# A two-layer graph network on one core: the convolutions' bias terms in PSUM, PSUM rings of three, and a ring of seven for the running sums

## The chip, the cores and the metric

The kernel runs on one core of one Trainium2 chip. The metric is the device time of one execution in microseconds (us). Before the change it was 2677.77 us, the median of three runs (2676.6 to 2678.57).

The engines are named as in the profile: PE (TensorE, matrix products and transposes), DVE (VectorE), ACT (ScalarE), POOL (GpSimd) and SP (SyncE). Here POOL issues all indirect transfers (gathers and scatters by a column of row numbers), and SP issues the plain loads and stores.

## The reference

The inputs are 50,000 nodes with 128 features, 25,000 edges sorted by target node, 128 features for each edge and one of 8 types for each edge. Cut to what matters:

```python
h = relu(layernorm(x))
h = relu(h@sw1 + segsum(xw1[type, src], dst) + h) + b1   # relational layer 1
x = x + (h@sw2 + segsum(xw2[type, src], dst) + b2)       # relational layer 2
h = relu(layernorm(x))
def conv(h, W, b):                    # three of these, layers 3, 4, 5
    agg = segsum(h[src] + edge, dst)
    return (agg @ W + b) * isd        # isd = max(indegree, 1) ** -0.5
h = relu(conv(h, W0, b0) + h)
h = relu(conv(h, W1, b1) + h)
x = x + conv(h, W2, b2)
```

A node without incoming edges has agg = 0 and isd = 1, so its value after a convolution needs no gather: it is relu(h + b).

## The kernel before

Five stages run one after the other, each a block of its own with a barrier behind it: the dense part with the index tables, the relational layers 1 and 2, and the convolutions 3, 4 and 5. The change touches only the function `conv`, which builds the last three.

A convolution works on 196 tiles of 128 sorted edges, in the steps of a software pipeline; seven tiles (U) make a half, and the buffers in SBUF hold two halves (RING = 14). Each engine runs one long, fixed list of instructions, written out in a loop over t, in which a step works on tile t minus its skew. For tile n:

- POOL (line 1043 in convolution 3, line 1047 in 4 and 5) gathers the 128 source rows into `state[:, n]`, with a column of row numbers from SBUF. Before it, it waits until the transposes of tile n - 14 are done. In convolution 5 POOL also scatters finished tile n - 8 to the result (line 1053), one scatter between two gathers.
- PE transposes the gathered rows and the edge features into one PSUM bank `t_ps` (lines 1164 and 1166), a ring of PS = 4 banks.
- DVE scans along the sorted edges (line 1111) and leaves running sums in `agg_t`, a ring of 4 in SBUF. The scan reads `joins` (SBUF, bytes) and `t_ps` (PSUM).
- PE multiplies `agg_t` by the weights into `p_ps` (line 1173), also a ring of 4 banks. The two rings fill all eight PSUM banks.
- ACT writes `shift` = bias times isd, one 128-column piece for each tile, into SBUF (line 1144), up to two halves ahead.
- DVE adds `shift` to the loaded residual `res`, a half at a time, 896 columns (line 1119, "the fold"). Both operands lie in SBUF.
- DVE forms out = `p_ps` * isd + `res` (line 1129): one operand in PSUM, one in SBUF.
- In convolutions 3 and 4, for the gathered rows that stand for nodes without incoming edges, DVE adds the bias to a half of `state` (line 1136, "the local addition": both operands in SBUF), and ACT applies relu to the half of `out_h` (line 1149) and of `state` (line 1152).

SP loads edges, residuals and, in convolution 3, `joins`, a half at a time, and stores the finished half of `out_h`. Its code isn't changed. There is no scheduler: the order on every engine is that of the loop, and semaphores with counts do the waiting.

Two instructions of the dense stage come up in the prediction: line 400 adds a bias in SBUF to a product in PSUM, and line 414 adds two operands in SBUF, both with 512 columns, while POOL issues scatters (line 602).

## Time and profile before

| | before |
|---|---|
| device time, median of 3 | 2677.77 us |
| profiled execution: device time | 2679.91 us |
| profiled execution: span | 2678.2 us |
| mean granted TensorE clock | 0.807 |
| POOL busy | 1991.7 us, 74% of the span |
| PE busy | 1846.9 us, 69% |
| DVE busy | 1722.4 us, 64% |
| ACT busy | 1185.3 us, 44% |
| gathers of convolution 3 run from / to | 1567.4 / 1837.2 us |
| gathers of convolution 4 run from / to | 1847.6 / 2127.9 us |
| gathers and scatters of convolution 5 run from / to | 2138.1 / 2671.8 us |

The busy shares are means over five stages with different limits, so the rows further down are taken stage by stage. A row of the timeline gives the start of an instruction, its duration, its engine and line, what it writes and reads, and in brackets how long the engine was idle before it and what it had waited for. "issue" there is idle time in which the engine waited for nothing that the profile shows. Durations of groups are in ns.

### The profile page before, as it was taken

What the parts mean: (1) busy time and instruction counts of PE and PEld (TensorE: products, weight loads), DVE (VectorE), ACT (ScalarE), POOL (GpSimd) and SP (SyncE); (2) the same over time, 40 slices, a digit from 0 to 9 for tenths busy, and PEclk for the clock granted to TensorE, in tenths of its full rate; (3) what the DMA queues carried; (4) which work ended last, traced back from release to release, by engine and by line L of the source; (5) the groups of instructions that cost most, each with busy time, mean ns of one, the idle gap of its engine ahead of it and who ended that gap; (6) DMA issues with size and microseconds to landing.
All of it is one profiled execution on the core that took longest, in us unless ns stands there. A gap on an engine that the chain in (4) does not pass through costs nothing. (4 is left out here: it accounts for less than half of the span.)

```text
span 2678.2 us, 48188 instructions
## 1 busy us (share of the span) xinstructions
PE 1846.9 (69%) x9807; PEld 1542.2 (58%) x9807; DVE 1722.4 (64%) x6274; ACT 1185.3 (44%) x3751; POOL 1991.7 (74%) x1974
## 2 busy tenths in 40 slices
PE   5776889269888887999999956555656544444343
PEld 4665677257777775888888845554555432323232
DVE  6886999446666665898998966666666633333332
ACT  6887999311111112777887834443334411010100
POOL 7777777767777775777777757776777677777777
PEclk9999999689999998999999976766666655555555
DMA  9999888334444433445544446665455432222221
GB/s 219 265 263 219 298 302 298 113 115 136 130 133 134 130 126 106 133 155 162 162 155 150 153 152 204 204 204 157 148 157 163 143 87 77 77 77 77 76 77 49
DMA packets 268515, 414.01 MB, mean 155 GB/s; under 512 B 53504, under 2 KB 141342, under 8 KB 268372
## 3 DMA queue, kind: packets, MB, share of 16 engines
q1 hardware_dynamic: 200226, 324.80, 39.0%
q0 software_dynamic: 62784, 85.13, 12.2%
q10 hardware_dynamic: 5362, 2.57, 0.5%
q14 instruction: 102, 0.84, 0.1%
q8 instruction: 41, 0.67, 0.1%
HBM read 250.01 MB, written 180.46 MB: 161 GB/s over the span
## 5 line engine op out<-in xcount | busy, mean ns | idle before, releaser
L946 PE MATMUL r_y_ps<-w,r_ht_masked 128*128 128x256 f32 x3136 | 751.6, 383 | 0.0
L1164 PE MATMUL c_t_ps<-ident,state 128*128 128x128 f32 x588 | 250.2, 425 | 556.4 <-DMA state<-h_table,slot_idx 433.1
L1111 DVE TENSOR_TENSOR_SCAN c_agg_t<-joins,c_agg_t,c_t_ps 128x128 f32<-128x128 uint8 x585 | 277.9, 475 | 525.8 <-PE c_t_ps L1166 520.8
L946 PEld LDWEIGHTS r_y_ps<-w,r_ht_masked 128*128 128x128 f32 x3136 | 572.5, 193 | 63.1 <-issue 0.2
L1047 POOL DMA_INDIRECT state<-h_table,slot_idx x392 | 421.1, 1074 | 139.4 <-issue 93.3
L1164 PEld LDWEIGHTS c_t_ps<-ident,state 128*128 128x128 f32 x588 | 113.1, 192 | 643.7 <-DMA state<-h_table,slot_idx 509.0
L1144 ACT ACTIVATE c_shift<-gb,isd_col 128x128 f32<-128x128 f32 x588 | 179.9, 386 | 447.1 <-DVE c_res L1119 437.5
L1173 PE MATMUL c_p_ps<-gw,c_agg_t 128*128 128x128 f32 x1176 | 344.6, 394 | 6.1 <-DVE c_out_h L1129 6.0
L889 ACT ACTIVATE r_odd<-r_y_ps,odd_col 128x128 f32<-128x128 f32 x392 | 143.9, 367 | 416.8 <-PE r_y_ps L946 415.1
L1173 PEld LDWEIGHTS c_p_ps<-gw,c_agg_t 128*128 128x128 f32 x1176 | 293.9, 307 | 12.2 <-DVE c_agg_t L1111 8.5
L778 DVE SCALAR_TENSOR_TENSOR r_msg<-r_a_ps,join_col,r_msg 128x128 f32<-128x128 f32 x390 | 136.1, 349 | 224.6 <-PE r_a_ps L939 220.0
L1043 POOL DMA_INDIRECT state<-h_table,state_idx x196 | 210.4, 1074 | 82.3 <-issue 42.1
L1053 POOL DMA_INDIRECT result<-c_out_h,end_idx x196 | 213.8, 1091 | 60.2 <-issue 51.1
L609 POOL DMA_INDIRECT state_idx<-row_of_node,src_c x196 | 199.2, 1016 | 68.2 <-issue 58.0
L602 POOL DMA_INDIRECT row_of_node<-slot_ids,end_idx x196 | 198.6, 1013 | 62.1 <-issue 43.9
L710 POOL DMA_INDIRECT r_src_h<-p_table,r_idx_now x196 | 187.0, 954 | 75.1 <-issue 55.5
L710 POOL DMA_INDIRECT r_src_h<-h_table,r_idx_now x196 | 185.5, 947 | 72.0 <-issue 53.7
L712 POOL DMA_INDIRECT r_dst_row<-in_x,r_idx_now x196 | 187.5, 957 | 59.8 <-issue 53.7
L1166 PE MATMUL c_t_ps<-ident,c_edge 128*128 128x128 f32 x588 | 231.2, 393 | 0.0
L712 POOL DMA_INDIRECT r_dst_row<-p_table,r_idx_now x196 | 185.4, 946 | 59.8 <-issue 49.1
L1129 DVE SCALAR_TENSOR_TENSOR c_out_h<-c_p_ps,isd_col,c_res 128x128 f32<-128x128 f32 x588 | 192.0, 327 | 0.4
L1149 ACT ACTIVATE c_out_h<-c_out_h 128x896 f32<-128x896 f32 x56 | 53.3, 951 | 286.3 <-DVE c_out_h L1129 286.3
(117 smaller groups left out, 4019.8 us busy)
## 6 DMA issues: line engine op xcount, KB each, us to landing
h_table<-h_ring SPq DMA_DIRECT2D x196, 256.0 KB, 4.5
c_edge<-in_edge SPq DMA_DIRECT2D x84, 448.0 KB
x_ring<-in_x SPq DMA_DIRECT2D x98, 256.0 KB
p_table<-p_out_ring SPq DMA_DIRECT2D x98, 256.0 KB
result<-res_ring SPq DMA_DIRECT2D x98, 256.0 KB
r_pair_bc<-pairs SPq DMA_DIRECT2D x56, 448.0 KB
c_res<-h_table SPq DMA_DIRECT2D x56, 448.0 KB
h_table<-c_out_h SPq DMA_DIRECT2D x56, 448.0 KB
```

The costliest lines, as they stand in the source:

```text
L602: pool.indirect_dma_start(self.row_of_node[:, :], bass.IndirectOffsetOnAxis(ap=self.end_idx[:, n:n + 1], axis=0), slot_ids[:, n:n + 1], No ...
L609: pool.indirect_dma_start(self.state_idx[:, n:n + 1], None, self.row_of_node[:, :], bass.IndirectOffsetOnAxis(ap=src_c[:, n:n + 1], axis=0 ...
L710: pool.indirect_dma_start(src_h[:, j, :], None, src_table[:, :], bass.IndirectOffsetOnAxis(ap=idx_now[:, j, 0:1], axis=0)).then_inc(src_go ...
L712: pool.indirect_dma_start(dst_row[:, j, :], None, dst_table[:, :], bass.IndirectOffsetOnAxis(ap=idx_now[:, j, 1:2], axis=0)).then_inc(dst_ ...
L946: last = nc.tensor.matmul(y_ps[s][:, 0:2 * P], ht_masked[:, (j - Y) % 7, q, :], w[:, 2 * q:2 * q + 2, :].rearrange("c r o -> c (r o)"), st ...
L1043: pool.indirect_dma_start(state[:, n, :], None, source[:, :], bass.IndirectOffsetOnAxis(ap=idx[:, n:n + 1], axis=0)).then_inc(gathered[n % ...
L1047: pool.indirect_dma_start(state[:, n, :], None, source[:, :], bass.IndirectOffsetOnAxis(ap=idx[:, n:n + 1], axis=0), bounds_check=EP - 1, ...
L1053: pool.indirect_dma_start(self.out[:, :], bass.IndirectOffsetOnAxis(ap=self.end_idx[:, n:n + 1], axis=0), out_h[:, n % RING, :], None, bou ...
L1111: nc.vector.tensor_tensor_scan(along(agg_t[:, s, :], n), along(self.joins[:, n * P:(n + 1) * P], n), along(t_ps[s][:, 0:P], n), agg_t[:, p ...
L1164: nc.tensor.matmul(t_ps[s][:, 0:P], state[:, n, :], self.ident[:, :], start=True, stop=False, is_transpose=True)
L1166: nc.tensor.matmul(t_ps[s][:, 0:P], edge[:, r, :], self.ident[:, :], start=False, stop=True, is_transpose=True).then_inc(t_done, 1)
L1173: nc.tensor.matmul(p_ps[s][:, 0:P], agg_t[:, s, :], w[:, :], start=True, stop=True).then_inc(p_done, 1)
```

## The change

PS goes from 4 to 3, so `t_ps` and `p_ps` use six PSUM banks. The two banks that are free take two new buffers: `shift_ps`, four pieces of 128 columns, and `bias_ps`, one copy of the bias. ACT now writes the pieces of `shift` into PSUM, and, once for each of convolutions 3 and 4, the bias. A bank holds four pieces and a half has seven tiles, so the fold is split into a part of 4 tiles (512 columns) and a part of 3 (384 columns); ACT may write a part only when DVE has folded the part before it, and starts a tile's piece three steps later than before. The local addition reads the bias from PSUM. `agg_t` gets a ring of 7 instead of 4. The lines of `conv` move down by 7 to 12 in the changed kernel (the scan to 1118, the fold to 1127, the output to 1138, the local addition to 1146, the pieces to 1156).

```diff
--- before.py
+++ after.py
@@ -38,7 +38,8 @@
 NP = DGROUPS * DG * P
 PAD_NODE = N
 GROUPS = TILES // U
-PS = 4
+PS = 3
+PART = 4
 PUT = 8
 HALF = TILES // 2
 SKIP = float(1 << 20)
@@ -985,11 +986,12 @@
             state = self.state
             edge = sb("edge", [P, RING, P])
             res = sb("res", [P, RING, P])
-            shift = sb("shift", [P, RING, P])
-            agg_t = sb("agg_t", [P, PS, P])
+            agg_t = sb("agg_t", [P, U, P])
             out_h = sb("out_h", [P, RING, P])
             t_ps = [ctx.enter_context(nc.psum_tensor(f"c{layer}_t_ps{i}", [P, 512], F32)) for i in range(PS)]
             p_ps = [ctx.enter_context(nc.psum_tensor(f"c{layer}_p_ps{i}", [P, 512], F32)) for i in range(PS)]
+            shift_ps = ctx.enter_context(nc.psum_tensor(f"c{layer}_shift_ps", [P, PART, P], F32))
+            bias_ps = ctx.enter_context(nc.psum_tensor(f"c{layer}_bias_ps", [P, 512], F32))
...
@@ -1012,7 +1015,7 @@
             residual = {3: self.h2_table[NP:NP + EP, :], 4: self.h3_table, 5: self.x2_slots}[layer]
             w, bias = self.gw[layer - 3], self.gb[layer - 3]
 
-            T, SCAN, W, OUT = 3, 4, 6, 8
+            T, SCAN, SHIFT, W, OUT = 3, 4, 3, 6, 8
             FOLD = OUT - 1
             DRAIN = OUT + U + 2
 
@@ -1024,6 +1027,10 @@
 
                 n = at(t, skew)
                 return n // U if n is not None and n % U == 0 else None
+
+            def part_of(n):
+
+                return 2 * (n // U) + (n % U >= PART)
 
             def half(t, g):
@@ -1100,28 +1107,30 @@
                 for t in range(TILES + DRAIN):
                     n = at(t, SCAN)
                     if n is not None:
-                        s, prev = n % PS, (n - 1) % PS
+                        s, a, prev = n % PS, n % U, (n - 1) % U
 
                         end = P - 1 if (n - 1) % 2 == 0 else 0
                         v.wait_ge(t_done, n + 1)
                         if layer == 3:
                             v.wait_ge(joins_loaded[n // U % 2], 16 * (n // RING) + 16)
-                        wait_for(v, p_done, n - PS + 1)
+                        wait_for(v, p_done, n - U + 1)
                         wait_for(v, agg_set, n)
-                        nc.vector.tensor_tensor_scan(along(agg_t[:, s, :], n), along(self.joins[:, n * P:(n + 1) * P], n),
+                        nc.vector.tensor_tensor_scan(along(agg_t[:, a, :], n), along(self.joins[:, n * P:(n + 1) * P], n),
                                                      along(t_ps[s][:, 0:P], n), agg_t[:, prev, end:end + 1] if n else 0.0,
                                                      ALU.mult, ALU.add).then_inc(agg_set, 1)
-                    g = half_at(t, FOLD)
-                    if g is not None:
-
-                        v.wait_ge(res_loaded[g % 2], 16 * (g // 2) + 16)
-                        v.wait_ge(shift_set, U * g + U)
-                        nc.vector.tensor_tensor(half(res, g), half(res, g), half(shift, g), ALU.add).then_inc(res_set, 1)
+                    n = at(t, FOLD)
+                    if n is not None and n % U in (0, PART):
+
+                        r, size = n % RING, PART if n % U == 0 else U - PART
+                        v.wait_ge(res_loaded[n // U % 2], 16 * (n // RING) + 16)
+                        v.wait_ge(shift_set, n + size)
+                        nc.vector.tensor_tensor(res[:, r:r + size, :], res[:, r:r + size, :], shift_ps[:, 0:size, :],
+                                                ALU.add).then_inc(res_set, 1)
                     n = at(t, OUT)
                     if n is not None:
                         s, r = n % PS, n % RING
                         v.wait_ge(p_done, n + 1)
-                        v.wait_ge(res_set, n // U + 1)
+                        v.wait_ge(res_set, part_of(n) + 1)
                         if last_layer:
                             wait_for(v, scattered[r], 16 * (n // RING))
                         else:
@@ -1132,16 +1141,19 @@
                     if g is not None and not last_layer:
 
                         v.wait_ge(t_done, U * g + U)
+                        v.wait_ge(bias_kept, 1)
                         own = state[:, U * g:U * g + U, :]
-                        nc.vector.tensor_tensor(own, own, bias[:, None, :].broadcast_to([P, U, P]), ALU.add).then_inc(local_set, 1)
+                        nc.vector.tensor_tensor(own, own, bias_ps[:, None, 0:P].broadcast_to([P, U, P]), ALU.add).then_inc(local_set, 1)
 
             @block.scalar
             def _(act):
+                if not last_layer:
+                    nc.scalar.activation(bias_ps[:, 0:P], bias[:, :], ACT.Copy).then_inc(bias_kept, 1)
                 for t in range(TILES + DRAIN):
-                    n = at(t, 0)
-                    if n is not None:
-                        wait_for(act, res_set, n // U - 1)
-                        nc.scalar.activation(shift[:, n % RING, :], bias[:, :], ACT.Copy,
+                    n = at(t, SHIFT)
+                    if n is not None:
+                        wait_for(act, res_set, part_of(n))
+                        nc.scalar.activation(shift_ps[:, n % U % PART, :], bias[:, :], ACT.Copy,
                                              scale=self.isd_col[:, n:n + 1]).then_inc(shift_set, 1)
                     g = half_at(t, OUT + U)
                     if g is not None and not last_layer:
@@ -1170,7 +1182,7 @@
                         s = n % PS
                         pe.wait_ge(agg_set, n + 1)
                         wait_for(pe, out_set, n - PS + 1)
-                        nc.tensor.matmul(p_ps[s][:, 0:P], agg_t[:, s, :], w[:, :], start=True, stop=True).then_inc(p_done, 1)
+                        nc.tensor.matmul(p_ps[s][:, 0:P], agg_t[:, n % U, :], w[:, :], start=True, stop=True).then_inc(p_done, 1)
```

The order of DVE's instructions in convolution 3, kernel before, around the second fold; the scan is printed there as SCALAR_TENSOR_TENSOR with `joins` as operand, and buffer numbers are kept.

```order
L1111 SCALAR_TENSOR_TENSOR c3_agg_t<-joins,c3_agg_t,c3_t_ps2 128x128
L1119 TENSOR_TENSOR c3_res<-c3_res,c3_shift 128x896
L1129 SCALAR_TENSOR_TENSOR c3_out_h<-c3_p_ps2,isd_col,c3_res 128x128
L1111 SCALAR_TENSOR_TENSOR c3_agg_t<-joins,c3_agg_t,c3_t_ps3 128x128
L1129 SCALAR_TENSOR_TENSOR c3_out_h<-c3_p_ps3,isd_col,c3_res 128x128
L1136 TENSOR_TENSOR state<-state,gb0 128x896
L1111 SCALAR_TENSOR_TENSOR c3_agg_t<-joins,c3_agg_t,c3_t_ps0 128x128
```

The same place in the changed kernel, up to the second part of that fold.

```order
L1118 SCALAR_TENSOR_TENSOR c3_agg_t<-joins,c3_agg_t,c3_t_ps1 128x128
L1127 TENSOR_TENSOR c3_res<-c3_res,c3_shift_ps 128x512
L1138 SCALAR_TENSOR_TENSOR c3_out_h<-c3_p_ps0,isd_col,c3_res 128x128
L1118 SCALAR_TENSOR_TENSOR c3_agg_t<-joins,c3_agg_t,c3_t_ps2 128x128
L1138 SCALAR_TENSOR_TENSOR c3_out_h<-c3_p_ps1,isd_col,c3_res 128x128
L1146 TENSOR_TENSOR state<-state,c3_bias_ps 128x896
L1118 SCALAR_TENSOR_TENSOR c3_agg_t<-joins,c3_agg_t,c3_t_ps0 128x128
L1138 SCALAR_TENSOR_TENSOR c3_out_h<-c3_p_ps2,isd_col,c3_res 128x128
L1118 SCALAR_TENSOR_TENSOR c3_agg_t<-joins,c3_agg_t,c3_t_ps1 128x128
L1138 SCALAR_TENSOR_TENSOR c3_out_h<-c3_p_ps0,isd_col,c3_res 128x128
L1118 SCALAR_TENSOR_TENSOR c3_agg_t<-joins,c3_agg_t,c3_t_ps2 128x128
L1127 TENSOR_TENSOR c3_res<-c3_res,c3_shift_ps 128x384
```

The fold and the local addition stand where they stood, with one operand of each now in PSUM; a second, smaller fold comes four tiles later. ACT's list at the start of convolution 3, kernel before:

```order
L1144 ACTIVATE c_shift<-gb,isd_col 128x128 x16
L1149 ACTIVATE c_out_h<-c_out_h 128x896
L1152 ACTIVATE state<-state 128x896
L1144 ACTIVATE c_shift<-gb,isd_col 128x128 x7
L1149 ACTIVATE c_out_h<-c_out_h 128x896
```

And in the changed kernel:

```order
L1151 ACTIVATE c_bias_ps<-gb 128x128
L1156 ACTIVATE c_shift_ps<-gb,isd_col 128x128 x13
L1161 ACTIVATE c_out_h<-c_out_h 128x896
L1164 ACTIVATE state<-state 128x896
L1156 ACTIVATE c_shift_ps<-gb,isd_col 128x128 x7
L1161 ACTIVATE c_out_h<-c_out_h 128x896
```

ACT still writes seven pieces between two pairs of relus, but is only 13 pieces in, instead of 16, at the first pair.

## Rows read from the trace of the kernel before

**Rows 1.** Windows of the three convolutions: busy us of each engine, clock, DMA.

```profile
1567.00:1838.00 271.00, 158.99 (x774) 138.83 (x774) 182.36 (x442) 107.54 (x249) 210.43 (x196) 0.69 0.66 199
...
1847.00:2129.00 282.00, 165.04 (x774) 147.72 (x774) 183.60 (x440) 107.68 (x250) 220.94 (x196) 0.68 0.51 152
...
2138.00:2672.00 534.00, 215.72 (x784) 160.25 (x784) 169.63 (x420) 59.61 (x195) 413.99 (x392) 0.50 0.27 77
```

**Rows 2.** Groups by line, POOL, three windows: busy, mean ns, idle before.

```profile
L1043 POOL DMA_INDIRECT state<-h_table,state_idx x196 | 210.4, 1074 | 82.3 <-issue 42.1 <-POOLq L117 22.9 <-PE c_t_ps L1166 17.4
...
L1047 POOL DMA_INDIRECT state<-h_table,slot_idx x196 | 220.9, 1127 | 69.8 <-issue 43.3 <-PE c_t_ps L1166 16.1 <-POOLq L117 10.3
...
L1053 POOL DMA_INDIRECT result<-c_out_h,end_idx x196 | 213.8, 1091 | 60.2 <-issue 51.1 <-DVE c_out_h L1129 7.6 <-DMA result<-c_out_h,end_idx 1.2
...
L1047 POOL DMA_INDIRECT state<-h_table,slot_idx x196 | 200.2, 1021 | 69.6 <-issue 50.0 <-POOLq L117 10.2 <-PE c_t_ps L1166 4.9
```

**Rows 3.** The same lines by themselves: duration ns min/median/max.

```profile
L1043 POOL DMA_INDIRECT state<-h_table,state_idx x196: 941/947/1832, 1567.4 to 1835.4; - x196
...
L1047 POOL DMA_INDIRECT state<-h_table,slot_idx x196: 993/1000/1757, 1847.6 to 2126.2; - x196
...
L1053 POOL DMA_INDIRECT result<-c_out_h,end_idx x196: 972/1008/1817, 2150.1 to 2670.8; - x196
```

**Rows 4.** Timeline, POOL, convolution 3: start, us, instruction [idle before].

```profile
1623.32 1.72 POOL L1043 DMA_INDIRECT state<-h_table,state_idx  x1 [0.30 <-issue]
1625.34 0.95 POOL L1043 DMA_INDIRECT state<-h_table,state_idx  x1 [0.30 <-issue]
1626.60 1.82 POOL L1043 DMA_INDIRECT state<-h_table,state_idx  x1 [0.31 <-issue]
```

**Rows 5.** Timeline, DVE, the same stretch.

```profile
1623.15 1.07 DVE L1119 TENSOR_TENSOR c_res<-c_res,c_shift 128x896 f32<-128x896 f32 x1
...
1626.51 1.08 DVE L1136 TENSOR_TENSOR state<-state,gb 128x896 f32<-128x896 f32 x1
...
1627.51 0.48 DVE L1111 TENSOR_TENSOR_SCAN c_agg_t<-joins,c_agg_t,c_t_ps 128x128 f32<-128x128 uint8 x1
...
1628.15 0.47 DVE L1111 TENSOR_TENSOR_SCAN c_agg_t<-joins,c_agg_t,c_t_ps 128x128 f32<-128x128 uint8 x1
```

**Rows 6.** Timeline, a scan on DVE beside a gather on POOL.

```profile
1609.86 0.94 POOL L1043 DMA_INDIRECT state<-h_table,state_idx  x1 [0.30 <-PE c_t_ps L1166]
...
1609.95 0.48 DVE L1111 TENSOR_TENSOR_SCAN c_agg_t<-joins,c_agg_t,c_t_ps 128x128 f32<-128x128 uint8 x1
```

**Rows 7.** Timeline, dense stage, two additions on DVE and two scatters on POOL.

```profile
49.06 0.67 DVE L400 TENSOR_TENSOR x_ring<-p_ps,b 128x512 f32<-128x512 f32 x1
...
49.43 0.97 POOL L602 DMA_INDIRECT row_of_node<-slot_ids,end_idx  x1 [0.30 <-issue]
...
50.69 0.67 DVE L414 TENSOR_TENSOR res_ring<-x_ring,gb 128x512 f32<-128x512 f32 x1
...
50.71 1.50 POOL L602 DMA_INDIRECT row_of_node<-slot_ids,end_idx  x1 [0.31 <-issue]
```

**Rows 8.** Groups by line and shape over the span, DVE and ACT.

```profile
L400 DVE TENSOR_TENSOR x_ring<-p_ps,b 128x512 f32<-128x512 f32 x98 | 66.0, 673 | 0.0
...
L1119 DVE TENSOR_TENSOR c_res<-c_res,c_shift 128x896 f32<-128x896 f32 x84 | 89.6, 1066 | 0.0
...
L1136 DVE TENSOR_TENSOR state<-state,gb 128x896 f32<-128x896 f32 x56 | 60.5, 1080 | 0.0
...
L1144 ACT ACTIVATE c_shift<-gb,isd_col 128x128 f32<-128x128 f32 x588 | 179.9, 386 | 447.1 <-DVE c_res L1119 437.5
```

**Rows 9.** Timeline, convolution 3: the late tile, then the relus.

```profile
1605.39 0.48 DVE L1111 TENSOR_TENSOR_SCAN c_agg_t<-joins,c_agg_t,c_t_ps 128x128 f32<-128x128 uint8 x1 [2.80 <-PE c_t_ps L1166]
...
1608.77 0.95 ACT L1152 ACTIVATE state<-state 128x896 f32<-128x896 f32 x1 [0.68 <-DVE state L1136]
```

**Rows 10.** Timeline, DVE, the end of convolution 3.

```profile
1840.62 1.66 DVE L1129 SCALAR_TENSOR_TENSOR c_out_h<-c_p_ps,isd_col,c_res 128x128 f32<-128x128 f32 x5
```

More of the change, by code:

```diff
@@ L1002, in conv @@
             joins_loaded = [sem(f"joins_loaded{i}") for i in range(2)]
-            t_done, agg_set, p_done, out_set, out_relu, local_set, local_relu, shift_set, res_set = (
+            t_done, agg_set, p_done, out_set, out_relu, local_set, local_relu, shift_set, res_set, bias_kept = (
                 sem("t_done"), sem("agg_set"), sem("p_done"), sem("out"),
-                sem("out_relu"), sem("local"), sem("local_relu"), sem("shift"), sem("res_set"))
+                sem("out_relu"), sem("local"), sem("local_relu"), sem("shift"), sem("res_set"),
+                sem("bias_kept"))
             ctx.callback(self.free, sems)
```

## The prediction

> **What bounds the kernel now.** The change touches only the three convolutions, so I read them apart, first by busy time in each stretch [rows 1]. In all three POOL is the busiest engine: 210.4 of 271 us in convolution 3, 220.9 of 282 in 4, 414.0 of 534 in 5. PE, DVE and ACT have 159, 182 and 108 us in convolution 3, and less of the longer ones.
>
> Next, POOL's own groups, to see whether POOL ever waits there [rows 2]. In convolution 3 its idle time is 82.3 us, of which 22.9 lie ahead of the first gather; the other 59.4 us over 195 gathers are 0.305 us each, and the timeline shows that same 0.30 before every gather, whatever it names as the releaser [rows 4]. In 4 it is (69.8 - 10.3) / 195 = 0.305 us again. So POOL waits for nobody: a stage lasts as long as its 196 gathers (in 5: gathers and scatters) take, plus a start and an end. Time is won there only if POOL's instructions get shorter.
>
> Do they have a part that can go? The mean of a gather in convolution 3 is 1074 ns [rows 2], but its median is 947, its minimum 941 and its maximum 1832 [rows 3]: most are alike and some are much longer. The timeline of POOL beside that of DVE shows which [rows 4, 5]. The gather that starts at 1623.32 lasts 1.72 us instead of 0.95; the fold (line 1119) ran from 1623.15 to 1624.22, 0.90 us past the gather's start. The one at 1626.60 lasts 1.82; the local addition (line 1136) ran to 1627.59, 0.99 past the start. Both gathers are longer by that overhang less 0.12 us. It looks as if a gather needs something 0.12 us after its start that these two additions hold to their end. Scans don't: the gather at 1609.86 has a scan over that point (1609.95 to 1610.43) and lasts 0.94 [rows 6].
>
> **What the additions hold.** Both read two operands in SBUF, the scan only one. The dense stage has the clean comparison: the addition of line 400, one operand in PSUM, covers the scatter that starts at 49.43, which lasts 0.97; that of line 414, same shape, both operands in SBUF, covers the one at 50.71, which lasts 1.50 [rows 7]. So it is the second SBUF operand and not the kind of operation.
>
> The Trainium skill has two statements on this in one place (SBUF — State Buffer, Who interferes with whom): that a VectorE instruction with two SBUF inputs contends with a GpSimd instruction that reads SBUF, and, against this change, that a tensor_tensor doesn't stall a DMA, since writing descriptors needs only the write side of the shared pair. By the first the long gathers go; by the second they have another cause and would stay. The rows at 50.71 and 1623.32 agree with the first and not with the second; it stays as a rival below.
>
> **The change part by part.**
>
> Fold and local addition with one operand in PSUM. I take what the long instructions have above the median. Convolution 3: 210.4 - 196 x 0.947 = 24.8 us. Convolution 4: 220.9 - 196 x 1.000 = 24.9 us. Convolution 5 has no local addition and only its scatters are long: 213.8 - 196 x 1.008 = 16.2 us, while its gathers have a mean of 1021 ns, which I leave as it is [rows 2, 3]. Together 65.9 us, over 56 + 56 + 28 additions 0.47 us each. Bounds: the new additions hold POOL for nothing (line 400's row) or just as long as line 414's (0.53 us each, nothing won) [rows 7]. I take the first, since the new form, one operand in SBUF and one in PSUM, is that of line 400. Gain: 65.9 us.
>
> The fold in two parts. Line 400 with 512 columns costs 673 ns and line 1119 with 896 costs 1066 [rows 8], so a column costs 1.02 ns and 384 columns 542 ns: 1.22 us for both parts where there was 1.07, 0.15 us more in seven tiles. The local addition I leave at 1.08. DVE was busy 182.36 / 196 = 0.93 us for a tile in convolution 3 [rows 1], so 0.95 now. POOL's new pace is 0.947 + 0.305 = 1.25 us for a tile there, 1.30 in 4 and 2.64 in 5. PE with 0.81 us and ACT with 0.55 for a tile in convolution 3 stay under it as well. The extra DVE time is hidden in the middle of a stage.
>
> It isn't at the end of one. The last fold used to stand before the last gather had landed; now its second part (192 to 195 are the last four tiles, 193 to 195 that part) stands in DVE's list after the last scan, between the last outputs. Before, the last five outputs ran back to back in 1.66 us [rows 10]. So 0.54 us in convolutions 3 and 4, 1.1 us in all; in 5 eight scatters are still to be issued after the last gather, 8 x (0.97 + 0.305) = 10.2 us [rows 3], which cover it. Bounds: 0, if the last outputs wait for PE anyhow, and 2 us, if the fourth product waits for a bank of the ring of three as well.
>
> Pieces of `shift`, later and into PSUM. ACT may write four pieces only between two folds, three DVE steps apart: 4 x 0.386 = 1.54 us [rows 8] in 3 x 1.25 = 3.75 us. Worst off is the third piece of the small part, which stands in ACT's list behind both relus, and the second relu waits for the local addition: 0.95 [rows 9] + 0.39 = 1.34 us after that addition, with two tiles (2.5 us) to the fold that needs it. Behind this fold the outputs queue, then the stores; all have slack. What a piece costs into PSUM no row here gives; it would have to double to matter. Taken at 0.
>
> Rings of three. PE may now run at most three tiles ahead of DVE's scan and of its output. That decides only while DVE catches up: scans then follow each other by 0.64 us [rows 5], plus folds and local addition 2.30 us in seven tiles, so 6.8 us for a half that POOL feeds in 8.75. A bank fewer lets PE stall for part of that, and POOL, which waits on transposes 14 tiles back, doesn't see it. Taken at 0. The ring of seven for `agg_t` only loosens a wait.
>
> One copy on ACT at the start of convolutions 3 and 4: 0.39 us before the first tile has landed, 0.
>
> **The sum.** The profiled execution took 2679.9 us, 2.1 more than the median. 2679.9 - 65.9 + 1.1 = 2615.1 for a profiled one, and 2613.0 on the median's footing.
>
> **Rivals.**
>
> *The additions still hold POOL*, because the hold goes with something other than the operand's place (the skill's second statement would make it so): the 65.9 us stay, and the time is 2678.9. For it: no row shows line 1136's form, a bias repeated seven times from PSUM. Against it: rows 7. Chance 0.03.
>
> *POOL is freed, and DVE with PE becomes the bound in convolutions 3 and 4.* A half in which the late tile comes with 2.80 us of idle DVE [rows 9] and DVE then needs its 6.8 us lasts 9.6 us instead of 8.75, if the two never overlap. Convolution 3 was at 271 / 28 = 9.7 us for a half and 4 at 10.1: gains of 28 x 0.1 = 3 and 28 x 0.5 = 14 us, with 16.2 from convolution 5: 33 us, 2645.7. Against it: a ring of 14 gathers lets the two overlap. Chance 0.05.
>
> *Slower: ACT and DVE in turn.* With one bank for the pieces, each part is written, folded, and only then the next is written. If nothing overlaps, a half is seven pieces 2.70 + two relus 1.90 + two folds 1.22 + local addition 1.08 + the scans and outputs between, of which at least 4 of 0.64 us stand between two folds = 9.5 us; with the late tile's 2.80 us in series it is 12.3 us, and convolutions 3 and 4 lose 28 x (2.6 + 2.2) = 134 us, less 16 in 5: 2797. It decides from 10.2 us for a half on (where 3 and 4 together lose the 16 us that 5 gains), that is, if 0.7 us of the late tile's wait is in series. Against it: the scans run while ACT writes, which takes 2.56 us of the 9.5 away. Chance 0.02.
>
> **How the numbers follow.** The forecast has 0.90. Its own range is 2605 to 2624: below, the hold may have cost other gathers a little too (convolution 3's minimum is 6 ns under its median, 1 us in 196), and runs differ by 2 us; above, ends of stages of 2 us and one addition in ten that still meets a hold, 7 us. The other cases hold 0.10 and lie above, so this range may stand as the whole one. A measurement of this kernel can tell about 0.2% (5.4 us) from no change: faster takes the forecast and the second rival, 0.95; same the first, 0.03; slower 0.02.
>
> **What would show it.** In the changed profile the gathers' maximum should fall to about their median, with means of 947, 1000 and 1008 ns for lines 1043, 1047 and 1053's successors and 0.305 us between them. A group of 168 folds should read 673 and 542 ns. The gathers' stretches should shrink to 245, 255 and 518 us. Idle POOL over 0.31 us between gathers would show the second rival, ACT pieces that release folds late the third, and long gathers under a fold the first. The prediction is wrong if the gathers stay long, or if POOL starts to wait.

## The result and the profile after

The changed kernel takes 2610.52 us (median of 4 runs, 2608.74 to 2613.48), the kernel before 2677.18 us beside it: the ratio is 0.9752, with a 95% interval of 0.9736 to 0.9767. The forecast was 2613.0 us. The profiled execution has a span of 2611.8 us, 66.4 less than before.

The windows of the three convolutions, kernel after (us of the window, then busy us of PE, PEld, DVE, ACT and POOL, granted clock, DMA share, GB/s), answer to [rows 1]:

```profile
1567.00:1812.00 245.00, 152.89 (x770) 125.34 (x770) 181.59 (x464) 106.96 (x245) 185.10 (x196) 0.75 0.74 220
1823.00:2078.00 255.00, 168.25 (x770) 138.13 (x770) 181.45 (x463) 106.94 (x246) 195.36 (x196) 0.69 0.58 168
2089.00:2606.00 517.00, 216.78 (x784) 160.52 (x784) 171.04 (x448) 61.04 (x196) 396.47 (x392) 0.50 0.28 80
```

POOL is busy for 185.1, 195.4 and 396.5 us; it was 210.4, 220.9 and 414.0. DVE and ACT do as much as before. POOL's groups by line in the same windows, and the durations of single instructions (min/median/max), to be read beside [rows 2, 3]:

```profile
L1050 POOL DMA_INDIRECT state<-h_table,state_idx x196 | 185.1, 944 | 83.2 <-issue 41.8 <-POOLq L118 23.8 <-PE c_t_ps L1178 17.7
...
L1054 POOL DMA_INDIRECT state<-h_table,slot_idx x196 | 195.4, 997 | 70.6 <-issue 42.7 <-PE c_t_ps L1178 16.8 <-POOLq L118 11.2
...
L1060 POOL DMA_INDIRECT result<-c_out_h,end_idx x196 | 196.7, 1004 | 60.1 <-issue 49.8 <-DVE c_out_h L1138 8.2 <-DMA result<-c_out_h,end_idx 1.2
...
L1054 POOL DMA_INDIRECT state<-h_table,slot_idx x196 | 199.8, 1019 | 70.9 <-issue 56.7 <-POOLq L118 11.5 <-DVE c_out_h L1138 2.7
```

```profile
L1050 POOL DMA_INDIRECT state<-h_table,state_idx x196: 940/944/1028, 1567.3 to 1810.9; - x196
...
L1054 POOL DMA_INDIRECT state<-h_table,slot_idx x196: 991/997/1015, 1823.1 to 2076.9; - x196
...
L1060 POOL DMA_INDIRECT result<-c_out_h,end_idx x196: 971/1005/1022, 2101.3 to 2604.4; - x196
```

The maxima are gone: 1832 ns is now 1028, 1757 is 1015, 1817 is 1022, and each mean lies at its median. POOL still waits for nobody: (83.2 - 23.8) / 195 = 0.305 us ahead of a gather, as before. What the new form of the local addition does to a gather is seen directly, as in [rows 4, 5]:

```profile
1797.87 1.08 DVE L1146 TENSOR_TENSOR state<-state,c_bias_ps 128x896 f32<-128x896 f32 x1
...
1798.42 0.94 POOL L1050 DMA_INDIRECT state<-h_table,state_idx  x1 [0.30 <-PE c_t_ps L1178]
```

The addition ran from 1797.87 to 1798.95, all around the start of the gather at 1798.42, and the gather lasts 0.94 us.

Where the 66.4 us come from, by the stretch from the first start to the last end of POOL's instructions in each convolution, and by the pauses of POOL between them (from the timelines of both kernels):

| | before | after | difference |
|---|---|---|---|
| convolution 3, gathers | 269.87 | 244.54 | -25.33 |
| pause to convolution 4 | 10.33 | 11.19 | +0.86 |
| convolution 4, gathers | 280.37 | 254.80 | -25.57 |
| pause to convolution 5 | 10.19 | 11.50 | +1.31 |
| convolution 5, gathers and scatters | 533.67 | 516.02 | -17.65 |

The sum is -66.4 us; the two stages ahead of the convolutions and the end of the program are as they were.

DVE's and ACT's groups, kernel after, beside [rows 8]:

```profile
L1127 DVE TENSOR_TENSOR c_res<-c_res,c_shift_ps 128x512 f32<-128x512 f32 x84 | 55.6, 662 | 0.0
...
L1127 DVE TENSOR_TENSOR c_res<-c_res,c_shift_ps 128x384 f32<-128x384 f32 x84 | 44.4, 529 | 0.1
...
L1146 DVE TENSOR_TENSOR state<-state,c_bias_ps 128x896 f32<-128x896 f32 x56 | 60.3, 1077 | 0.0
...
L1156 ACT ACTIVATE c_shift_ps<-gb,isd_col 128x128 f32<-128x128 f32 x588 | 187.5, 357 | 695.9 <-DVE c_res L1127 693.3 <-PEq L118 2.6
```

The two parts of a fold take 662 and 529 ns, the local addition 1077 as before; a piece of `shift` is a little cheaper into PSUM (357 ns, 386 before).

### The profile page after: what moved, and what is told of

Read it like the earlier page. It is cut to its first block and busy times, and to the rows that moved or that the text cites. A ratio compares the mean times of both kernels' runs of the same rounds, so it can differ in the third digit from the quotient of the medians.

```text
span 2611.8 us, 48414 instructions
## 1 busy us (share of the span) xinstructions
PE 1853.8 (71%) x9807; PEld 1528.3 (59%) x9807; DVE 1725.9 (66%) x6358; ACT 1189.7 (46%) x3753; POOL 1921.6 (74%) x1974
## 3 DMA queue, kind: packets, MB, share of 16 engines
q0 software_dynamic: 62784, 85.13, 12.9%
## 5 line engine op out<-in xcount | busy, mean ns | idle before, releaser
L1176 PE MATMUL c_t_ps<-ident,state 128*128 128x128 f32 x588 | 243.2, 414 | 474.9 <-DMA state<-h_table,slot_idx 381.7
L1156 ACT ACTIVATE c_shift_ps<-gb,isd_col 128x128 f32<-128x128 f32 x588 | 187.5, 357 | 695.9 <-DVE c_res L1127 693.3
L1054 POOL DMA_INDIRECT state<-h_table,slot_idx x392 | 395.1, 1008 | 141.5 <-issue 99.3
L1185 PE MATMUL c_p_ps<-gw,c_agg_t 128*128 128x128 f32 x1176 | 341.2, 388 | 21.5 <-DVE c_out_h L1138 20.4
L1185 PEld LDWEIGHTS c_p_ps<-gw,c_agg_t 128*128 128x128 f32 x1176 | 277.0, 290 | 50.4 <-DVE c_agg_t L1118 32.1
L1050 POOL DMA_INDIRECT state<-h_table,state_idx x196 | 185.1, 944 | 83.2 <-issue 41.8
L1060 POOL DMA_INDIRECT result<-c_out_h,end_idx x196 | 196.7, 1004 | 60.1 <-issue 49.8
L713 POOL DMA_INDIRECT r_dst_row<-p_table,r_idx_now x196 | 185.1, 944 | 59.7 <-issue 46.3
L1178 PE MATMUL c_t_ps<-ident,c_edge 128*128 128x128 f32 x588 | 223.3, 380 | 0.0
L956 PE MATMUL r_t_ps<-ident,r_src_h 128*128 128x128 f32 x392 | 114.1, 291 | 90.5 <-DMA r_src_h<-h_table,r_idx_now 59.6
```

Of the source, the lines that this page charges most:

```text
L713: pool.indirect_dma_start(dst_row[:, j, :], None, dst_table[:, :], bass.IndirectOffsetOnAxis(ap=idx_now[:, j, 1:2], axis=0)).then_inc(dst_ ...
L1054: pool.indirect_dma_start(state[:, n, :], None, source[:, :], bass.IndirectOffsetOnAxis(ap=idx[:, n:n + 1], axis=0), bounds_check=EP - 1, ...
L1060: pool.indirect_dma_start(self.out[:, :], bass.IndirectOffsetOnAxis(ap=self.end_idx[:, n:n + 1], axis=0), out_h[:, n % RING, :], None, bou ...
L1176: nc.tensor.matmul(t_ps[s][:, 0:P], state[:, n, :], self.ident[:, :], start=True, stop=False, is_transpose=True)
L1178: nc.tensor.matmul(t_ps[s][:, 0:P], edge[:, r, :], self.ident[:, :], start=False, stop=True, is_transpose=True).then_inc(t_done, 1)
L1185: nc.tensor.matmul(p_ps[s][:, 0:P], agg_t[:, n % U, :], w[:, :], start=True, stop=True).then_inc(p_done, 1)
```

## Experiments

The theory: an addition on DVE with two operands in SBUF keeps POOL from going on with an indirect transfer until the addition ends, and POOL sets the pace of the convolutions. The rivals: the rings, the two-part fold or the later pieces brought the time; or the hold belongs to one operation or to its length. All stretches below are taken as in the table above; the changed kernel's are 244.5, 254.8 and 516.0 us.

**The rings alone (e3).** The kernel before with

```diff
-PS = 4
+PS = 3
-            agg_t = sb("agg_t", [P, PS, P])
+            agg_t = sb("agg_t", [P, U, P])
...
-                        wait_for(v, p_done, n - PS + 1)
+                        wait_for(v, p_done, n - U + 1)
```

> The kernel before with the PSUM rings cut to three and the running sums in a ring of seven, nothing else (two banks stay empty). Theory: POOL sets the pace and never waits, so the rings change nothing: within 2 us of the kernel before, and the stretches of gathers of 270, 280 and 534 us stay. Only the ends of convolutions 3 and 4 may show the fourth product waiting for a bank, 0.2 to 0.4 us each. Rival, the rings bring a part of the 66 us or cost some of it: over 5 us either way.

Measured: ratio to the kernel before 1.0001 (0.9990 to 1.0012), stretches 266.0, 282.8 and 532.0 us. So the rings bring nothing and cost nothing outside this interval. The stretches didn't stay, though: they moved by -3.9, +2.4 and -1.6 us, with gathers up to 1.86 us long as before. When DVE's additions meet the gathers changes a little with everything else, and a stretch with holds in it moves by some us with that: laid over e3's gathers as described further down, the additions hold 64.7 us, where it was 67.5. The pause after convolution 3 was 11.36 us, not 10.33, and the one after convolution 4 10.37, not 10.19. From the end of the last scan to the end of the last output it took 1.97 us at both ends, 1.58 before, since the second last product came late: DVE waited 0.43 us for it. The rest of the 11.36 is a last scan that ended 0.65 us later after the last gather.

**The folds' pieces back in SBUF (e1).** The changed kernel with

```diff
-            shift_ps = ctx.enter_context(nc.psum_tensor(f"c{layer}_shift_ps", [P, PART, P], F32))
+            shift_ps = sb("shift_sb", [P, PART, P])
```

> The changed kernel with the pieces of shift back in SBUF (a ring of four pieces, the fold still in two parts, the bias of the local addition still in PSUM). Theory, two operands in SBUF hold POOL from 0.12 us after a gather's start to their own end: laying the 168 folds of the changed kernel's trace over its gathers gives 26 + 24 + 35 gathers held by 7.3 + 7.4 + 6.2 us in convolutions 3, 4 and 5, so some 21 us back, about 2631 us, and gathers up to 1.5 us long. Rival, the gain came from the shorter fold, the rings or the later pieces: no gather over 1.05 us, 2610 to 2612 us.

Measured: 0.9824 of the kernel before (0.9805 to 0.9843); stretches 250.9, 258.4 and 522.8 us, together 16.7 longer than in the changed kernel. The long gathers are back, up to 1.42 us in convolution 3 (min/median/max), 1.53 in 4, and the scatters of convolution 5 up to 1.30:

```profile
L1050 POOL DMA_INDIRECT state<-h_table,state_idx x196: 940/945/1416, 1564.3 to 1814.2; - x196
```

**The local addition back in SBUF (e2), and as another operation (e7).** The changed kernel with the first, or with the second of these:

```diff
-                        nc.vector.tensor_tensor(own, own, bias_ps[:, None, 0:P].broadcast_to([P, U, P]), ALU.add)
+                        nc.vector.tensor_tensor(own, own, bias[:, None, :].broadcast_to([P, U, P]), ALU.add)
...
+                        nc.vector.scalar_tensor_tensor(out=own, in0=own, scalar=1.0, in1=bias[:, None, :].broadcast_to([P, U, P]), op0=ALU.mult, op1=ALU.add)
```

> The changed kernel with the bias of the local addition read from SBUF again, the folds in PSUM. Theory: convolutions 3 and 4 get back the holds of 56 local additions; overlaid on the changed kernel's trace these are 10.0 + 11.5 us (40 gathers), at most 16 + 15 us as in the kernel before, convolution 5 is as in the changed kernel: 2632 to 2641 us. Rival, place of the operand does not matter: 2610 us.

> The changed kernel with the local addition as another operation, scalar_tensor_tensor (state times 1.0 plus bias), both operands in SBUF. Theory, two operands in SBUF hold POOL whatever the operation: as with the plain addition in SBUF, 2622 to 2636 us, gathers up to 1.9 us long. Rival, the hold belongs to tensor_tensor alone: 2610 us, no gather over 1.05 us.

Measured: 0.9831 (0.9805 to 0.9857) and 0.9839 (0.9818 to 0.9860); stretches 252.5, 268.8, 515.7 and 252.1, 267.6, 515.7 us. Convolutions 3 and 4 together lose 21.9 us in e2 and 20.4 in e7, convolution 5, which has no local addition, nothing. The time of e2, 2629.14 us, lies below the range expected; the kernel before took 2674.03 us beside it, 2677.18 beside the changed kernel. The operation makes no difference, so the hold goes with the operands and not with tensor_tensor.

**Both in SBUF, all else changed (e6).** The edits of e1 and e2 together.

> The changed kernel with fold and local addition both in SBUF again: two-part fold, late pieces, rings of three and seven, nothing read from PSUM that was not before. It shows what the place of the operands alone is worth. Theory, the holds of both add up: the stretches of POOL were longer by 16.7 us with the folds in SBUF and by 21.9 us with the local addition in SBUF, so 39 us over the changed kernel, about 2648 us. Rival, the place is the whole of the gain: 2676 us; and if the order or the pieces bring the gain: 2610 us.

Measured: 0.9889 (0.9863 to 0.9915), 2645.26 us; stretches 258.3, 268.2 and 521.6 us, 32.7 longer than in the changed kernel. So with the fold in two parts the place of the operands is worth 32.7 us of the 68.5, and the other 35.8 come from what else the change does; with e3, that isn't the rings. I had given it all to the place. The 32.7 are also less than the 39 expected: the holds of e1 and e2 don't simply add up.

**The whole fold in SBUF, the local addition in PSUM (e5).** The kernel of e3 with

```diff
+            bias_ps = ctx.enter_context(nc.psum_tensor(f"c{layer}_bias_ps", [P, 512], F32))
...
+                    nc.scalar.activation(bias_ps[:, 0:P], bias[:, :], ACT.Copy).then_inc(bias_kept, 1)
...
-                        nc.vector.tensor_tensor(own, own, bias[:, None, :].broadcast_to([P, U, P]), ALU.add)
+                        nc.vector.tensor_tensor(own, own, bias_ps[:, None, 0:P].broadcast_to([P, U, P]), ALU.add)
```

> The kernel before with rings of three and of seven, and only the local addition's bias in PSUM: the fold stays whole (896 columns) with both operands in SBUF. Theory: what is left are the holds of 84 whole folds; overlaid on the trace of before these are 12.4 + 11.8 + 16.9 = 41 us in convolutions 3, 4 and 5, so about 2650 us, some 24 us more than the two-part fold in SBUF (16.7 us over the changed kernel by POOL's stretches), since a fold twice as long is met more often and held on for longer. Rival, a fold holds the same whatever its length: 2627 us.

Measured: 0.9895 (0.9875 to 0.9915); stretches 253.9, 263.3 and 530.3 us, 32.1 longer than in the changed kernel. Against e3, from which e5 differs only in the place of the local addition's bias (and ACT's one copy of it), the stretches of convolutions 3 and 4 are 12.1 and 19.5 us shorter (that of convolution 5, where nothing differs, 1.8): this is the place alone, with nothing split. 84 whole folds hold POOL for 32.1 us, 168 part folds for 16.7 (e1). By the condition found below, the whole folds hold 61 of POOL's instructions for 0.54 us each, the part folds of e1 96 for 0.18 each: more are met, but each for much less. e1 differs from e5 in the later pieces too, so the length as the only cause is argued and not shown.

**When a gather is held.** An overlay adds up, from the starts and ends in one trace, for how long the additions would hold each gather. Those in the expectations came out too high (41 for 32, 21 for 17 us), so I laid each addition over the gathers once more, in the trace of e6, for starts that nearly fall together (DVE's addition and POOL's gather, two pairs):

```profile
1972.66 0.67 DVE L1127 TENSOR_TENSOR c_res<-c_res,c_shift_sb 128x512 f32<-128x512 f32 x1
...
1972.68 1.51 POOL L1054 DMA_INDIRECT state<-h_table,slot_idx  x1 [0.30 <-issue]
...
1635.90 0.94 POOL L1050 DMA_INDIRECT state<-h_table,state_idx  x1 [0.30 <-issue]
...
1635.91 0.72 DVE L1127 TENSOR_TENSOR c_res<-c_res,c_shift_sb 128x512 f32<-128x512 f32 x1
```

In the first pair the addition starts 0.02 us before the gather and the gather lasts 1.51 us, instead of 1.00. In the second it starts 0.01 us after the gather: the gather lasts 0.94, and the addition 0.72 instead of 0.67. In the traces of before, e1, e2, e5, e6 and e7 all 68 gathers and scatters for which the addition started 0.01 to 0.19 us earlier are long (1.17 us at least), and all 66 for which it started at the same time or up to 0.19 us later are not (1.02 us at most). So for additions with two operands in SBUF it is decided at the gather's start: whichever of the two comes first goes on. An addition loses 0.06 us at most, and only if it begins in the gather's first 0.1 us: the folds of e6 that begin 0.1 to 0.3 us after a gather's start take 0.67 us again. A gather that is held goes on as if it had started some 0.12 us before the addition's end. With that condition the sums of the overlays and the stretches (less those of the changed kernel) agree:

| kernel | overlay: folds | overlay: local additions | together | stretches longer by |
|---|---|---|---|---|
| before | 36.9 | 30.6 | 67.5 | 68.5 |
| e1, two-part folds in SBUF | 17.2 | 0 | 17.2 | 16.7 |
| e2, local additions in SBUF | 0 | 22.3 | 22.3 | 21.9 |
| e5, whole folds in SBUF | 32.9 | 0 | 32.9 | 32.1 |
| e6, both, folds in two parts | 12.9 | 21.2 | 34.1 | 32.7 |

From the kernel before to e6 the folds' holds fall from 36.9 to 12.9 us, most likely because they are half as long, and those of the local additions from 30.6 to 21.2, which are as long as before but meet the gathers elsewhere. Why they meet them less often wasn't tried by itself, and the two-part fold wasn't tried without the later pieces.

**One operand in SBUF (e8).** The changed kernel with

```diff
-                        nc.vector.tensor_tensor(own, own, bias_ps[:, None, 0:P].broadcast_to([P, U, P]), ALU.add)
+                        nc.vector.tensor_scalar(own, own, 0.0, None, ALU.add)
```

> The changed kernel with the local addition as an operation with one operand, in SBUF, and a constant (state plus 0.0); the bias of the nodes without edges is left out. Theory, only a second operand in SBUF holds POOL: 2608 to 2611 us, no gather over 1.05 us. Rival, the Trainium skill (SBUF — State Buffer, Who interferes with whom), by which a one-operand tensor_scalar can run in a mode with two ports and then contends with GpSimd too: then 56 operations of 0.5 to 1.1 us hold gathers, 5 to 20 us more, and the operation is shorter than the 1.08 us of the addition.

Measured: 0.9787 (0.9762 to 0.9812); stretches 248.1, 259.1 and 515.7 us, 7.9 longer than in the changed kernel in convolutions 3 and 4 together. DVE's group, and one operation beside a gather:

```profile
L1146 DVE TENSOR_SCALAR state<-state 128x896 f32<-128x896 f32 x56 | 35.3, 631 | 0.0
```

```profile
1612.58 0.62 DVE L1146 TENSOR_SCALAR state<-state 128x896 f32<-128x896 f32 x1
...
1612.68 1.34 POOL L1050 DMA_INDIRECT state<-h_table,state_idx  x1 [0.30 <-PE c_t_ps L1178]
```

The operation takes 631 ns for 896 columns, 0.6 of the addition's time, and the gather at 1612.68 lasts 1.34 us: the operation ends at 1613.20, 0.52 after the gather's start, less 0.12 is 0.40. But here the start doesn't settle it. This gather began 0.50 us ahead of the operation and is held all the same:

```profile
1710.62 1.24 POOL L1050 DMA_INDIRECT state<-h_table,state_idx  x1 [0.30 <-PE c_t_ps L1178]
...
1711.12 0.62 DVE L1146 TENSOR_SCALAR state<-state 128x896 f32<-128x896 f32 x1
```

All 19 operations of this trace that begin 0.22 to 0.55 us after a gather's start do that, and each of these gathers ends 0.12 to 0.13 us after the operation. The five that begin 0.56 to 0.70 us after it are held themselves (690 to 836 ns, where others take 617) and the gather isn't. In e2, 33 additions with two operands began while a gather ran, and none of these gathers lies more than 0.02 us above the median. So against this operation a gather has a second point at which it can be held, about 0.55 us after its start. Of the time above the median, 5.2 us belong to gathers that the operation preceded and 2.9 to the others.

So my theory is too narrow as I wrote it: one operand in SBUF holds POOL as well if DVE runs the operation in its fast form. That it is the fast form, and not some other trait of the operation, is argued: no run has the operation in a slow form. The rule of the Trainium skill (SBUF — State Buffer, Who interferes with whom) that such a mode contends with GpSimd is the one that this run bears out.

**The same in the dense stage (e4).** The changed kernel, and in the dense stage

```diff
+                    nc.vector.tensor_tensor(both[:, :], self.b2[:, :], self.gb[2][:, :], ALU.add).then_inc(both_set, 1)
...
-                        nc.vector.tensor_tensor(tiles(res[:, r2, :]), x2[:, r2, :, :], each(self.gb[2]), ALU.add).then_inc(res_set, 1)
+                        nc.vector.tensor_tensor(tiles(res[:, r2, :]), tiles(p2[(j - LN2) % 2][:, :]), each(both), ALU.add).then_inc(res_set, 1)
...
-                        wait_for(pe, x2_set, g - 1)
+                        wait_for(pe, res_set, g - 1)
```

> The changed kernel, and in the dense stage the addition of line 415 (two operands in SBUF) reads the product in PSUM and the sum of both biases, added once, in SBUF; the product's bank is given back one addition later. The trace of the changed kernel shows POOL's scatters and gathers ending that stage at 534.1 us, 26 us after DVE's last instruction (507.0 us), and their holds there add up to 22.9 us. Theory: these go and the stage ends 20 to 23 us earlier, about 2589 us. Rival, the stage is bound by its DMA (0.88 to 1.0 of the engines busy to 400 us) and the later bank stalls PE: 0 to 5 us, or slower.

Measured: 2591.55 us, 0.9687 of the kernel before (0.9670 to 0.9703), against 0.9752 and (e10) 0.9768 for the changed kernel. POOL's second group of that stage, min/median/max:

```profile
L615 POOL DMA_INDIRECT state_idx<-row_of_node,src_c x196: 940/944/1125, 268.0 to 511.8; - x196
```

Line 610's gathers, the last of the stage, went up to 1431 ns and ended at 534.1 us in the changed kernel; here the last one starts at 511.8 us. The stage's scatters went up to 1538 ns there, and go up to 1047 here. In sum POOL's 392 instructions take 376.0 us instead of 398.4. The first gather of convolution 3 starts at 1547.3 instead of 1567.3 us, the 20 us that were expected. DMA engines that are busy for 0.88 to 1.0 of the time, up to 450 us, didn't bind this stage: its end was POOL's.

**Folds two steps earlier (e9), and the changed kernel again (e10).** e9 is e4 with

```diff
-            T, SCAN, SHIFT, W, OUT = 3, 4, 3, 6, 8
-            FOLD = OUT - 1
+            T, SCAN, SHIFT, W, OUT = 3, 4, 1, 6, 8
+            FOLD = OUT - 3
```

> The kernel with the dense addition in PSUM, and in the convolutions the folds two steps earlier (FOLD 5 for 7, the pieces two steps earlier too), so that the last fold stands in DVE's list ahead of the last scan. Theory on the ends: in the changed kernel POOL's pause between convolutions was 11.19 and 11.50 us where it was 10.33 and 10.19, since the last part's fold (0.55 us) and the wait of the fourth last product for a bank stand behind the last scan; with the fold out of the way the pauses fall to 10.2 to 10.8 us, 1 to 2 us in all, 2588 to 2591 us. Rival, the residual or the pieces then come too late and DVE waits: the stretches of 245, 255 and 516 us get longer, or the pauses stay.

> The changed kernel as it is, for the comparison on one chip. Theory: 0.973 to 0.977 of the kernel before, POOL's stretches 245, 255 and 516 us, pauses of 11.2 to 11.5 us at the ends of convolutions 3 and 4. If the longer pause of 11.50 us was the late landing of the last gather (3.01 us from its end to the transpose instead of 2.17), it is not longer than 11.2 us here.

Measured: e9 0.9691 (0.9678 to 0.9704), e10 0.9768 (0.9755 to 0.9782). POOL's stretches are 244.5, 254.6 and 515.7 us in e9 and 244.9, 255.3 and 516.6 in e10; its pauses are 11.41 and 11.32 us in e9, 11.80 and 10.90 in e10. The pauses of e4, which e9 is to be held against, are 11.46 and 11.21 us: the earlier fold doesn't shorten them, so the rival that they stay holds, and in part the one on the pieces too. For e10 both pauses lie outside the 11.2 to 11.5 us expected, one above and one below, so a single pause says little. Where POOL has no holds, its stretches repeat better: together they are 1.4 us longer in e10 than in the first trace of the same kernel. DVE at the end of convolution 4 in e9:

```profile
2050.75 0.69 DVE L1132 TENSOR_TENSOR c_res<-c_res,c_shift_ps 128x512 f32<-128x512 f32 x1 [1.29 <-ACT c_shift_ps L1161]
...
2057.26 0.78 DVE L1143 SCALAR_TENSOR_TENSOR c_out_h<-c_p_ps,isd_col,c_res 128x128 f32<-128x128 f32 x2 [0.28 <-PE c_p_ps L1190]
```

The fold at 2050.75 waited 1.29 us for ACT's pieces (46 folds wait for them in e9, 39.2 us in all, and POOL's stretches don't grow by it). The last outputs still start late: at 2057.26 after 0.28 us of waiting for a product. In the changed kernel the same place, at the end of convolution 4, has the fold from 2082.00 to 2082.54 and then a wait as well:

```profile
2083.76 0.35 DVE L1138 SCALAR_TENSOR_TENSOR c_out_h<-c_p_ps,isd_col,c_res 128x128 f32<-128x128 f32 x1 [0.37 <-PE c_p_ps L1185]
```

How long the ends take is seen best in two parts, from the ends of the last gather, the last scan and the last output (after convolution 3 / after 4, us):

| kernel | last gather to last scan | last scan to last output |
|---|---|---|
| before | 3.47 / 3.38 | 1.58 / 1.58 |
| e3, rings of three | 4.12 / 3.17 | 1.97 / 1.97 |
| e5, rings of three | 5.47 / 3.91 | 1.50 / 1.49 |
| changed kernel | 3.47 / 3.99 | 2.44 / 2.26 |
| e4 | 3.74 / 3.79 | 2.44 / 2.17 |
| e9, e4 with earlier folds | 4.15 / 4.10 | 1.97 / 1.97 |

So the earlier fold does take its time out of the second part, and the scan comes later by about as much. Rings of three cost 0.39 us there in e3 and nothing in e5, which has the same rings and whole folds too. What differs after convolution 4 is TensorE's granted clock: it stayed at 1.00 (2.4 GHz) from 2092.0 to 2096.0 us in e5, where the last product took 0.27 us. In e3 it was 0.50 (1.2 GHz) from 2129.95 to 2131.20 us, and the last product took 0.42, after PE had been busy for 0.40 us of the 2 us from 2127.0 on (1.04 us of the 2 from 2092.0 in e5). In e9 it was 0.50 as well, from 2055.5 to 2058.0 us. So the ring of three seems to count only while PE is slow; no run sets the clock by itself, and a ring of four for the products alone wasn't tried. In e10 the second pause is 10.90 us with the last transpose 2.42 us after the last gather's end, in the changed kernel's first trace 11.50 with 3.01 us: that part comes from the transfer and differs from run to run. The first pause of e10, 11.80, has its last scan end 4.40 us after the gather, 3.47 in the first trace.

e4 is the fastest kernel of the study, and e9 can't be told from it.

## Why the prediction was right, and where it was not

- *POOL sets the pace and never waits.* Held: 0.305 us between instructions in every kernel here, but for single waits in convolution 5 (1.76 us at most, in e3).
- *65.9 us of holds go.* 68.5 went. The size came from the median, and the medians themselves fell a little (944, 997 and 1005 ns for 947, 1000 and 1008); in e10, where the first is 947 again, it is 67.2. That fall isn't the change's doing: e3, with the additions of the kernel before, has 945, 997 and 1006 ns.
- *The operand's place decides.* The result is what the place alone gives, since an addition that doesn't hold POOL may have any length and stand anywhere. From e3 to e5 the place of the local addition's bias alone brings 31.6 us in convolutions 3 and 4. But my working, 0.47 us for each of 140 additions, left out that the same additions hold less even in SBUF when the fold is in two parts: e6 has 35.8 of the 68.5 us without any new operand in PSUM. I had priced the split as 0.15 us of hidden cost and no gain. That did not move the forecast; for a kernel with the split alone it would have been wrong. And "the second SBUF operand" is too narrow: in e8 an operation with one operand in SBUF holds POOL.
- *A gather needs something 0.12 us after its start.* Wrong in the timing: for these additions it is decided at the start, and 0.12 us is how much sooner a held one goes on than the addition ends. So [rows 6] don't show that scans hold nothing, as that scan began 0.09 us after the gather. The changed kernel does show it: there 122 of POOL's instructions begin under a scan with more than 0.12 us to go, and none takes more than 1.02 us.
- *The ends: 1.1 us.* Mis-sized: 2.17 us (0.86 + 1.31), a little over the upper bound of 2 us. Of this 1.54 lie between the last scan and the last output (0.86 + 0.68), where I had counted 1.08 for the second part of the last fold. That fold and a late product share them: moving the fold ahead takes 0.47 and 0.20 us out (e4 to e9), and the wait for the product stays, which goes with rings of three and a slow PE (e3 and e5). The other 0.6 us are the last gather of convolution 4, which landed later.
- *Fold of 673 and 542 ns, 168 of them.* 662 and 529.
- *Pieces later and into PSUM, rings of three, DVE's extra time: nothing in the middle of a stage.* Held: the stretches are the sum of POOL's instructions and gaps. ACT does wait for folds, 693 us in all where it was 437.5 [rows 8], and nobody waits for that in the changed kernel; two steps earlier (e9) somebody does.
- *Stretches of 245, 255 and 518 us.* 244.5, 254.8 and 516.0.
- *The second statement of the Trainium skill (SBUF — State Buffer, Who interferes with whom), that a tensor_tensor doesn't stall a DMA.* Not borne out for indirect transfers that POOL issues: 1.51 us for a gather in e6 that lasts 1.00 alone.

## What to carry to other kernels

Where POOL issues indirect transfers back to back, compare the mean of these instructions with their median first: here, where most weren't held, the difference times their count was what DVE took from them (65.9 us read, 68.5 won). Then look which DVE operations read two operands from SBUF, or one in the fast form, and give one operand a place in PSUM, or make them shorter; e4 took 20 us out of another stage with one changed addition. It only counts where POOL ends the stage, and that is read at the stage's end, not from the busy shares: there the DMA engines looked like the limit.

## What the runs showed of the hardware

- Between an addition with two operands in SBUF and a gather, which of the two waits is settled at the gather's start, to within 0.02 us (e6). A gather that comes second waits for all of the addition but the last 0.12 us; an addition that comes second loses 0.05 us (0.72 for 0.67) in the gather's first 0.1 us and later nothing.
- An addition of 512 columns costs the same with an operand in PSUM as with both in SBUF (662 ns in the changed kernel, 668 in e1), so the move costs DVE nothing.
- A one-operand operation of 896 columns in SBUF takes 631 ns, and holds POOL, also when it begins 0.22 to 0.55 us after the gather (e8).
